# Order of TensorE's work within a step of block-sparse attention: both score pairs first, two maximum slots, all value products, then the other slots

## The diff under test

In a step the order was: scores of pair 0, a slot, scores of pair 1, a slot, the first part of the value products, a slot, their second part, a slot, and the slots that are left. Now it is: scores of pair 0, scores of pair 1, two slots, both parts of the value products, and the slots that are left. The two work banks are used in the same turn, and VectorE's, ScalarE's and the DMA queues' programs are untouched. Steps without slots keep their order.

```diff
                     if q < UNIT_STEPS:
                         scores(b, hf, q, 0)
-                    more()
-                    if q < UNIT_STEPS:
                         scores(b, hf, q, 1)
-                    more()
+                    more(2)
                     ending = (b, hf, q - 1) if q else (*prior, UNIT_STEPS - 1) if prior else None
                     if ending:
                         for _ in values(*ending):
-                            more()
+                            pass
                     more(MAX_SLOTS)
```

## The computation

```python
x = x + attn(layernorm(x))          # blocks of 64; the change is in here
x = x + xattn(layernorm(x), ctx)    # 77 keys
x = x + ffn(layernorm(x))           # 8 experts, top 2, and a shared expert

def attn(...):                       # nb = 16 blocks of 64 tokens
    first_ctx  = attend(qb[:, :, 0], k, v)                 # blocks 0 and 15 see all keys
    second_ctx = attend(qb[:, :, 1], k2, v2)               # keys of blocks 0, 1, 2, 15
    # blocks 2..13: keys of block 0, of the three blocks around, and of block 15
    band = concatenate([first_band, inner, last_band], -1)
    aw = softmax(band)
    mid_ctx = aw[..., wn:4*wn] @ exp_v + aw[..., :wn] @ vb[:, :, 0] + aw[..., -wn:] @ vb[:, :, -1]
    ...
```

## Baseline

| what | value |
|---|---|
| median of 3 runs (lowest, highest) | 1072.93 us (1066.18, 1073.18) |
| the profiled execution: its time, its span | 1077.69 us, 1076.0 us |
| PE busy, share of the span | 889.8 us, 83% |
| DVE busy | 664.4 us, 62% |
| ACT busy | 459.9 us, 43% |
| granted TensorE clock, mean of the span | 0.885 |
| window 250 to 300 us (inside the units): PE, DVE, ACT busy, clock | 46.66, 37.09, 26.69 of 50 us, 1.00 |
| window 350 to 400 us: PE, DVE, ACT busy, clock | 46.52, 37.44, 25.54 of 50 us, 0.99 |
| DVE L726, the reductions of the slots, window 60 to 560 us: x570 | busy 287.4 us, 526 ns of one, idle before them 96.4 us |

### One profiled run, no edit

The page is one execution under the profiler, slowest core; times in us unless marked ns, Lnnn a source line. Parts: engine busy times, 40 slices in busy tenths (PEclk is TensorE's granted clock), DMA queues, the critical chain, the costliest instruction groups (busy, mean ns, idle before and its releaser), DMA issues.

```text
span 1076.0 us, 31141 instructions
## 1 busy us (share of the span) xinstructions
PE 889.8 (83%) x11038; PEld 596.2 (55%) x11039; DVE 664.4 (62%) x1468; ACT 459.9 (43%) x787; POOL 323.9 (30%) x313
## 2 busy tenths in 40 slices
PE   2998676999998999989898677875299769999992
PEld 1564332444444454544445556765189658888882
DVE  5662476867675767667681266675656526666662
ACT  1331201554544455545558343433144325555551
POOL 4110000010101010100101225453377716677766
PEclk9999795999999999989999765656589979999997
DMA  5648600012121213131300396222243275566652
GB/s 166 190 146 197 216 2 2 25 50 46 45 66 40 57 34 73 35 74 33 75 3 4 99 313 201 92 68 79 100 158 123 107 258 85 100 105 117 114 94 25
DMA packets 106118, 102.66 MB, mean 95 GB/s; under 512 B 12403, under 2 KB 95552, under 8 KB 105872
## 3 DMA queue, kind: packets, MB, share of 16 engines
q1 hardware_dynamic: 90384, 83.65, 27.1%
q0 software_dynamic: 15616, 17.36, 9.0%
HBM read 46.93 MB, written 47.06 MB: 87 GB/s over the span
## 4 chain that ended last, share of the span: by engine, by line
PE 69%; DVE 13%; issue 8%; DMA 3%; POOL 2%; SPq 2%; ACT 2%; DVEq 0%; ACTq 0%; POOLq 0%
PE banks L1448 13%; PE banks L1238 10%; PE banks L1461 6%; PE banks L1191 6%; DVE mx L726 5%; PE banks L1161 4%; PE banks L1187 4%; PE banks L1213 3%; PE banks L1192 3%; PE banks L1388 3%; PE banks L1401 2%; PE banks L1363 2%; PE banks L1428 2%; PE banks L1211 2%; SPq L551 2%
## 5 line engine op out<-in xcount | busy, mean ns | idle before, releaser
L726 DVE TENSOR_REDUCE mx<-banks 128x1 f32<-128x320 f32 (+2 forms) x576 | 290.2, 526 | 97.1 <-PE banks L1192 46.5
L1031 ACT ACTIVATE probs<-banks 128x640 f32<-128x640 f32 (+1 forms) x288 | 213.2, 775 | 216.3 <-PE banks L1219 156.2
L1448 PE MATMUL banks<-xT,w_hi 128*128 128x256 f16 x896 | 160.6, 278 | 3.5 <-ACT xT L1101 1.4
L1238 PE MATMUL banks<-probs,v 128*32 128x128 f32 (+2 forms) x3840 | 153.4, 275 | 2.3 <-issue 1.4
L1448 PE MATMUL banks<-xT,w_lo 128*128 128x256 f16 x448 | 124.3, 278 | 0.0
L386 POOL DMA_DIRECT2D q_stack<-mT x32 | 17.4, 550 | 349.3 <-DVE mT L742 349.1
L1191 PE MATMUL banks<-k_stack,q_stack 128*64 128x128 f16 x768 | 95.7, 247 | 13.3 <-DVE mx L726 7.8
L1238 PEld LDWEIGHTS banks<-probs,v 128*32 128x32 f32 x3840 | 82.6, 110 | 40.3 <-issue 13.8
L1448 PEld LDWEIGHTS banks<-xT,w_hi 128*128 (+1 forms) x896 | 89.1, 99 | 17.4 <-issue 4.9
L1192 PE MATMUL banks<-k_stack,q_stack 128*64 128x192 f16 (+1 forms) x768 | 97.2, 252 | 0.0
L1191 PEld LDWEIGHTS banks<-k_stack,q_stack 128*64 128x64 f16 x768 | 43.5, 108 | 88.4 <-DVE mx L726 36.2
(11 more groups left out here) (185 smaller groups left out, 1545.1 us busy)
## 6 DMA issues: line engine op xcount, KB each, us to landing
slots<-blank SPq DMA_DIRECT2D x10, 1060.0 KB, 14.7
w_raw<-in_w_all SPq DMA_DIRECT2D x9, 768.0 KB, 5.4
k_stack<-qk_parts SPq DMA_DIRECT2D x96, 64.0 KB, 2.2
q_stack<-qk_parts SPq DMA_DIRECT2D x96, 64.0 KB, 2.1
blk_rows<-slots SPq DMA_DIRECT2D x20, 265.0 KB, 3.1
w_raw<-slots SPq DMA_DIRECT2D x20, 265.0 KB, 3.3
v_rows<-v_out SPq DMA_DIRECT2D x16, 272.0 KB, 4.0
v<-v_rows SPq DMA_DIRECT2D x8, 544.0 KB, 4.5
```

The lines of the kernel that those rows point to most:

```text
L726: nc.vector.tensor_reduce(mx[:, pair, col:col + 1], WORK[r][:, 0:width], AX.X, ALU.max).then_inc(work_used[r], 1)
L1031: nc.scalar.activation(probs[q % 3][:, 2 * p:2 * p + 2, 0:width], ST[p][:, :, 0:width], ACT.Exp, scale=SCALE).then_inc(exped[p], 1)
L1238: last = nc.tensor.matmul(PO[32 * k:32 * k + 32, bank, at:at + tokens.stop - tokens.start], V[hf][:, which, key_tile, h * VW:h * VW + 32], ...
L1448: last = nc.tensor.matmul(ps[:, base + r, GROUP * m:GROUP * m + GROUP], w[:, e, which, c, P * m:P * m + P], (x_lo if lo else x_hi)[r][:, c ...
```

## A guess before measuring

The two work banks coupling TensorE and VectorE were taken to bound each step: +0.13 us, or +0.19 in wide steps, over 84 steps gave +11 to +16 us, the rest about unchanged, so 1087 us, range 1074 to 1102.

## Timing with the edit

The edit saved 0.59% of the run time.

Over 20 runs each, the changed kernel took 1069.05 us (1057.58 to 1079.58) and the kernel before 1074.32 us (1066.18 to 1081.4). The ratio is 0.9941, 95% interval 0.9915 to 0.9967: 0.6% faster, where 1.3% slower was forecast. The ratio leaves out two slow runs of the changed kernel (1074.47 and 1079.58 us), each over 1.5% above its fastest. The profiled execution of the changed kernel took 1065.11 us, its span is 1063.4 us.

What follows compares the result with a forecast made beforehand.

Steps and rivals of the forecast that it cites:

- The coupling by the two work banks: Inside a unit, TensorE and VectorE wait on each other through two banks; a five-slot step takes 2.92 us, VectorE idling 0.35.
- The stall ahead of the fifth slot: In the changed order slots three to five run together, so TensorE waits about 0.65 us before the fifth.
- The path round a 320-wide step: Third slot to reduction 0.38, three reductions 1.54, release 0.04, second slot 0.26, value products 0.83: 3.05 us instead of 2.92.
- the term of the three reductions: In a changed five-slot step, VectorE's three reductions in a row take 1.54 us, at 0.51 each.
- The +0.19 us in the wide steps: Steps with wide scores or values, taken as bound by TensorE, were estimated to get 0.19 us longer each.
- The four-slot steps about nothing: Steps with four slots instead of five were forecast to change by about nothing.
- Merged scores lie off this path: Putting both pairs' scores together was claimed not to lie on the 3.05 us way round a changed step.
- The strongest other side: If only matmul switches count, 84 steps lose some 0.3 us each, about 1048 us; faster by over 1% had chance 0.07.

## Looking back

### Why the prediction was wrong

A slot is the work by which TensorE fills one of two work banks, which VectorE then reduces; only then can TensorE fill it again. A step has four or five slots, the scores of two pairs of heads, and the value products in two parts.

The main cause of the outcome: the change is two changes of opposite sign. Putting the scores of both pairs together, with two slots behind them, alone made the kernel 1.3% faster (ratio 0.987, 1058.9 us against 1072.6). Putting the value products together, so that three slots follow each other, alone made it 0.9% slower (1.009, 1081.8 us). Both together gave 0.994.

**The coupling by the two work banks: right.** The prediction said that VectorE's turn on a bank binds a step even though VectorE has idle time. With reductions over a quarter of the columns and nothing else changed the kernel took 1038.1 us instead of 1072.6, and the changed order 1019.2.

**The stall ahead of the fifth slot: right.** The slot was forecast to start 0.93 us after the third, and does (327.29 to 328.22 in the changed kernel). The stall was put at about 0.65 us; from the start of the fourth slot it is 0.77, less the 0.16 that a slot takes is 0.61. The second slot of the next step waits for its bank, as forecast.

**The path round a 320-wide step: the term of the three reductions was too large.** It was put at 3 x 0.51 = 1.54 us, from a merged row of five reductions in 2.57 us. That row hides an idle gap of about 0.12 us. Two reductions with both banks full start 0.41 us apart, so the second is out of the way early and the third waits for its own slot and not for VectorE: the three took 1.42 us. The path is two round trips of one bank (0.93 + 0.92), a slot and the value products. The value products were put at 0.83 and took 0.79. Without these two errors the forecast of 3.05 us would have been 2.89, and the chip gave 2.91 against 2.92 before: +0.13 us a step became -0.01.

**The +0.19 us in the wide steps: wrong.** No trace row of such a step stood behind it; 0.65 us of stall less 0.45 us of switches comes near it. The table has the means of the steps, from the start of one step's exponentials to the next's, over the three of the seven units with slots that kept the upper level of 2.4 GHz in both traces (the third, fifth and seventh, granted clock 1.00). Steps 6 and 7 have 2.83 and 2.89 in both kernels. The five-slot steps with wide scores or values (0, 1, 9, 10 and 11) give +0.01 on average:

```
step           0     1     2     3     4     5     8     9    10    11    12    13    14    15
before      3.27  2.96  3.64  3.67  3.81  3.09  3.37  2.97  2.93  3.54  3.11  2.81  2.66  1.57
changed     3.14  3.12  3.52  3.40  3.91  3.02  3.23  2.78  3.08  3.61  2.91  2.91  2.18  1.87
```

**"The four-slot steps about nothing": wrong.** Steps 2, 3 and 14 have four slots and take 0.12, 0.27 and 0.48 us less. In step 14 no third slot follows the value products, so none stalls; that the removed switches make its gain is argued from the order and was not tested alone. In steps 2 and 3 transposes of the unit before's outputs (L1265) go to the first bank in the third slot's place, and they do stall. Step 2 of the third unit, the kernel before, then the changed one:

```profile
298.93 0.66 PE L1265 MATMUL banks<-ident,oT 128*128 128x128 f32 x4
...
300.39 0.25 PE L1191 MATMUL banks<-k_stack,q_stack 128*64 128x128 f16 x2 [0.55 <-DVE att L764]
...
301.18 0.64 PE L1238 MATMUL banks<-probs,v 128*32 128x128 f32 x16
```

```profile
293.49 0.66 PE L1265 MATMUL banks<-ident,oT 128*128 128x128 f32 x4 [0.46 <-DVE mx L726]
...
294.95 0.25 PE L1191 MATMUL banks<-k_stack,q_stack 128*64 128x128 f16 x2 [0.41 <-DVE att L764]
...
295.35 0.76 PE L1238 MATMUL banks<-probs,v 128*32 128x128 f32 x24
```

The gain is behind them. From the start of the transposes until their bank is free for the next step's first slot are 1.46 us in both kernels, with VectorE's work on the outputs between. In the changed order the scores of both pairs fit into that time, in the order of before those of one pair; so from the transposes to the next value products are 1.86 us instead of 2.25, which is more than the 0.26 us lost ahead of the transposes (1.93 instead of 1.67 from the start of the step's value products). Step 15, which waits for the last maxima, gives 0.30 us back. That leaves 0.57 us of the 0.74 us by which the slots' part of these units got shorter.

By size, in us a unit: the seven 320-wide five-slot steps were forecast at +0.91 and gave -0.21, the five wide ones +0.95 and +0.06, the others nothing and -0.57. The first, the path with its three reductions, is the costliest miss.

**"Merged scores lie off this path": right for the changed order, and not asked for the order of before.** In the order of before the path goes third slot, fourth slot, its bank's round trip, first slot, second scores, second slot, value products: there the second scores, 0.26 us, are on the path, and a slot ahead of them passes its wait on to them. This miss costs the forecast of the whole no number, since the step of before was measured; but the single forecast hid that one half was a gain. Had the two halves of the change been walked separately, with 0.41 us between full banks, they would have come out at 2.79 and 3.03 us a step against 2.92 (at 2.80 and 3.07 with 0.51 us); the chip gave 2.78 and 3.04.

**The strongest other side**, 0.3 us off all 84 steps and 1048 us, did not come either: it would need the switches to be the only cost, and the values put together alone were slower with two switches fewer.

What stays open: the 2.7 us by which the two parts' changes of the whole stretch don't add up (-16.8 and +10.5 against -3.6). They lie in the units where TensorE's granted clock fell to its lower level in some or all of the traces. The changed kernel spent 33.2 us of the stretch at that level, the kernel before 29.8, and the kernels with the scores or the values together 25.9 and 29.6. That is the direction that the missing gain asks for, but no run here held these units at one level, so the clock's share was not separated.

### What to carry to other kernels

When an order is changed in two places, walk the loop of semaphores for each place alone, in the old order as well as the new: gains and losses can hide each other. With two buffers between a producer and a consumer, three productions in a row stall on the first one's round trip; work put between them can be worth more than the change of matmul kind that it costs. Here, with a round trip of 0.93 us against 0.16 for a slot, the best order tried keeps a piece of the value products between the third and the fourth slot. How much it matters hangs on the round trip: with short reductions the order with three slots in a row beat the old one by 1.8% (1019.2 us against 1038.1), and the scores alone put together were not run with them. Don't take a pitch from a merged row of several instructions: look at their single starts, for the row can hold gaps.

### What the runs showed of the hardware

Reductions on VectorE overlap at their ends. Of 0.49 us each, two in a row whose banks were full started 0.41 us apart (327.67 and 328.08 in the changed kernel); one whose bank was just filled started 0.38 us after the slot's first matmul. The Trainium skill, page "VectorE: DVE Perf Modes", section "The DRAIN you can't avoid", says that the next operation waits until the pipe is empty, and that one that is not held starts earlier; the 0.41 us agree with the second half of that.

A change between kinds of matmul costs TensorE about 0.10 us here, at a granted clock of 1.00. In the changed kernel the second pair's scores start 0.16 us after the first pair's (328.48 to 328.64), and the slot behind them 0.24 after that; a slot behind a slot whose bank is free takes 0.16 (327.29 to 327.45), a slot followed by other work 0.26. The three kinds differ in how they tile the array: 50 rows by 64 columns, 128 by 64, and 128 by 32. The Trainium skill, page "TensorEngine Tiling (Array Packing)", section "Key Properties", says that changing the tiling mode drains TensorE, while another tile of the same mode doesn't; the 0.16 against 0.26 us agree with it. Scores and slots are both in float16, so the type of the data does not explain their switch.

Reading every fourth column cut a 320-wide reduction from 0.49 to 0.24 us, close to what the widths 512, 320 and 256 (0.69, 0.49, 0.43) give when the line through them is drawn on to 80.
